# A DLRM tower on one core: stages moved to other steps, the last step written out, and an unused product in some steps

## The chip, the cores and the metric

One core of a Trainium2 chip runs the whole kernel. The metric is the device time of one execution in microseconds; smaller is better. Before the change three runs took 228.23, 228.64 and 229.38, so the median is 228.64.

## What is computed

512 samples go through a recommendation tower. Each sample has 256 dense features and 26 ids, one for each of 26 tables; the tables lie one behind the other in one array.

```python
e = stack([tbl_f[ids[:, f]] for f in range(26)], axis=1)       # 512 x 26 x 64
x = layer_norm(dense @ Wd.T, gd, bd)                           # 512 x 128
y = layer_norm(einsum('bnd,ed->bne', e, Ws), gs, bs)           # 512 x 26 x 128
y = layer_norm(einsum('bne,pn->bep', y, Wsi), gsi, bsi)        # 512 x 128 x 32
T = concatenate([x[:, None, :], swapaxes(y, 1, 2)], axis=1)    # 512 x 33 x 128
Z = einsum('bnd,bmd->bnm', T, T)                               # 528 pairs below the diagonal
z = layer_norm(Z[:, TRIL_I, TRIL_J] @ Wl.T, gl, bl)[:, :384]   # of 512 columns
h = relu(concatenate([z, dense], 1) @ W_top1 + b_top1)         # 512 x 512
h = relu(h @ W_top2 + b_top2)                                  # 512 x 256
out = h @ W_top3                                               # 512 x 1
```

All of it is in float32.

## The kernel before, in words

The batch is cut into four rounds of 128 samples, and a round into eight groups (GROUPS), so that there are 32 steps (STEPS); step s brings in group s. A group has four tiles of gathered rows, or two where s mod 8 is 2, 5 or 7. Each engine runs its own program of steps, written out by hand in one order, and semaphores tie them together; nothing is scheduled at run time, and each engine works strictly down its list.

The work of one group:

- GpSimd gathers its rows by indirect DMA (L308), one DMA a tile.
- PE turns the gathered tiles (turn_gathers, L373) into a bank of ps_u; ScalarE copies them out (copy_gathers, L613); PE multiplies by Ws (project, L383) into ps_u, which has two halves used in turn.
- ScalarE squares and sums (square_u, L619) and takes the root (root_u, L627); VectorE inverts and scales into u_norm (L835, L843).
- One step later (MIX = 1) PE mixes the 26 features into 32 (mix_features, L395) in ps_y, which has no second half. VectorE shifts it out (shift_y, L851), ScalarE squares it (square_y, L633), VectorE sums it (sum_y, L858), ScalarE takes the root (root_y, L638), VectorE inverts and scales into rows (L862, L868).
- Two steps later (PAIR = 2) PE makes the pair products of 16 samples (pairs, L409) in the one bank ps_z; ScalarE copies ps_z into z_raw (copy_z, L656) three times a round, and place_x (L644) writes the dense row of a round's samples into rows.

The work of a whole round, once its pairs are there, is laid over the steps of the next round. A constant tells by how many steps a stage stands behind the round's first step: VectorE's 32 x 32 turns of z_raw (turn_z, L887) at GROUPS+1 and +2; PE's turn of the pairs (turn_pairs, L416) and ScalarE's copies of it (copy_pairs, L662) at +2 and +3; the interaction layer (interaction_layer, L423, chunks of 512 columns) at +4 and +5; its statistics (stats_l, L892, and root_l, L667) and scaling (scale_l, L901) at +5; its turn on PE (turn_layer, L430) and the scaled copy on ScalarE (L673) at +6; the top layers (top1, L447, in two halves; relu1, L681; top2, L458; relu2, L687) at +7, +8 and +9. All these stages of PE share the one bank ps_p. The order on PE within a step is

```python
turn_gathers(s)
other_stages(s)
project(s)
mix_features(s - MIX)
pairs(s - PAIR)
```

and on ScalarE copy_gathers(s) stands at the head of a step, root_y(s - 1) near its end; of the statistics' step root_l stands ahead of root_y. On VectorE the order is shift_y(s - 1), invert_u(s), scale_u(s), sum_y(s - 1), then stats_l and turn_z where they are due, then invert_y(s - 1), scale_y(s - 1), then scale_l.

The last step of PE is written out, because two groups and the whole last round's pairs, layer and top are left over then; ScalarE and VectorE run two more steps of the loop with nothing new. PE makes the output of the first 384 samples late in it (L495), into ps_p, and ScalarE copies it out (L748) before ps_p is used for the last round's turned layer (late_turn_layer, L437). The one store of the 512 outputs is SP's (L295).

Of the kernel before, what the change touches and what calls it, by code (L numbers as in the profile page):

```python
# [8 lines left out]
B = 512  # L9
NF = 26  # L10
D = 64
E = 128
# [3 lines left out]
H1, H2 = 512, 256  # L16
# [3 lines left out]
BT = 128  # L20
# [20 lines left out]
MIX = 1  # L41
PAIR = 2
STEPS = ROUNDS * GROUPS
# [51 lines left out]
def dlrm_tower(nc, tbl, ids, base, ident, vecs, bs_row, ws_t, wsi_rows, places, slots, dense_t, wd_t, wl_chunks, picks, w1, w2, out):  # L95
# [4 lines left out]
    with ctx:  # L100
# [157 lines left out]
        def late_turn_bank(n):  # L258

            return (ps_u[:, 0, 0, :, :], ps_u[:, 0, 1, :, :], ps_p[:, :].rearrange("p (k e) -> p k e", e=E))[n].rearrange(  # L260
                "p k e -> p (k e)")

# [9 lines left out]
        def _(sp):  # L272
# [20 lines left out]

            sp.wait_ge(out_copied, 2)
            sp.dma_start(out, y_out[:, :]).then_inc(stored, 16)  # L295
# [17 lines left out]
        def _(pe):  # L313
# [148 lines left out]
            def late_top1_dense(chunks):  # L462

                pe.wait_ge(u_scaled, STEPS)
                if chunks[-1] > 1:
                    pe.wait_ge(y_shifted, STEPS)
                    pe.wait_ge(z_copied, len(Z_COPIES) * ROUNDS)
                for c in chunks:
# [23 lines left out]

            def output(b0, b1):
                for k in range(H2 // 128):
                    mm = nc.tensor.matmul(ps_p[0:1, b0:b1], col("w3", k), h2[:, k, b0:b1],  # L495
                                          start=(k == 0), stop=(k == H2 // 128 - 1))
                mm.then_inc(out_mm, 1)

            def other_stages(s):
                for r, chunks in due_of(s, TURN_PAIRS):  # L500
                    if chunks != (4,):
                        pe.wait_ge(zt_copied, len(TURN_PAIRS) * r + 1)
                    elif r > 0:
# [3 lines left out]
                    turn_pairs(r, chunks, ps_p[:, :])  # L507
                for r, chunks in due_of(s, LAYER):
                    pe.wait_ge(zt_copied, len(TURN_PAIRS) * (r + 1))
                    interaction_layer(r, chunks, ps_p[:, :])  # L510
# [7 lines left out]
            def step(s):  # L518
                turn_gathers(s)
                other_stages(s)  # L520
                project(s)
                if live(s - MIX):
                    mix_features(s - MIX)
                if live(s - PAIR):
                    pairs(s - PAIR)
                if s == 0:
# [14 lines left out]
                if s == 9:  # L541
                    place_sums(4)

            pe.wait_ge(ident_in, 16)
# [6 lines left out]
            s = STEPS - 1  # L551
            turn_gathers(s)
            mix_features(s - 1)
            project(s)
            pairs(s - 2)
            other_stages(s)
# [6 lines left out]
            for n, chunks in enumerate(LATE_TURNS[:2]):  # L563
                turn_pairs(LAST, chunks, late_turn_bank(n))
            pe.wait_ge(zt_copied, len(TURN_PAIRS) * LAST + 1)
            interaction_layer(LAST, LATE_TURNS[0], ps_y[:, 1, :])
            pe.wait_ge(h2_ready, LAST)
            turn_pairs(LAST, LATE_TURNS[2], late_turn_bank(2))
            for n, chunks in enumerate(LATE_TURNS[1:]):
                pe.wait_ge(zt_copied, len(TURN_PAIRS) * LAST + n + 2)  # L570
# [9 lines left out]
            output(BT * LAST, B)  # L580

        @block.scalar
        def _(act):
# [74 lines left out]
            def copy_pairs(r, n, chunks, bank):  # L658
                act.wait_ge(z_turned, len(TURN_PAIRS) * r + n + 1)
                wait(act, l_mm, r)  # L660
# [43 lines left out]
            def step(s):  # L704
                if live(s):
                    copy_gathers(s)
                for r, chunks in due_of(s, TURN_PAIRS):
                    copy_pairs(r, 0 if chunks == (4,) else 1, chunks, ps_p[:, :])
                if live(s):
                    square_u(s)  # L710
                    root_u(s)
                if due(s, RELU1) and live(s):
                    relu1(round_at(s, RELU1))
# [4 lines left out]
                if due(s, TURN_L):  # L718
                    scale_l(round_at(s, TURN_L), ps_p[:, :])
                if live(s - PAIR) and (s - PAIR) % BANKS in Z_LAST:  # L720
                    copy_z(s - PAIR)
                if live(s - MIX):
                    root_y(s - MIX)
                if due(s, RELU1) and not live(s):
                    relu1(LAST - 1)
                if due(s, TOP2) and live(s):
                    relu2(round_at(s, TOP2))
                if s == 0:
# [11 lines left out]
            for s in range(STEPS + PAIR):  # L740
                step(s)
            copy_pairs(LAST, 0, LATE_TURNS[0], late_turn_bank(0))
            relu2(LAST - 1)
            copy_pairs(LAST, 1, LATE_TURNS[1], late_turn_bank(1))
            copy_pairs(LAST, 2, LATE_TURNS[2], late_turn_bank(2))
            root_l(LAST)
            act.wait_ge(out_mm, 1)
            nc.scalar.copy(y_out[:, 0:BT * LAST], ps_p[0:1, 0:BT * LAST]).then_inc(out_copied, 1)  # L748
            late_scale_l(0)
# [3 lines left out]
            late_relu2(0)  # L753
            act.wait_ge(out_mm, 2)
            nc.scalar.copy(y_out[:, BT * LAST:], ps_p[0:1, BT * LAST:]).then_inc(out_copied, 1)

        @block.vector
        def _(dve):
# [113 lines left out]
            def turn_z(r, part):  # L872

                if part == Z_ORDER[0]:
                    dve.wait_ge(z_copied, len(Z_COPIES) * (r + 1))
                    wait(dve, z_turned, len(TURN_PAIRS) * r)
                elif part == "sums":
# [48 lines left out]
            def step(s):  # L926
                if live(s - MIX):
                    shift_y(s - MIX)
                if live(s):
                    invert_u(s)  # L930
                    scale_u(s)
                if live(s - MIX):
# [27 lines left out]
            place_wsi()  # L960
            for s in range(STEPS + PAIR):
                step(s)
            for part in Z_ORDER:
                turn_z(LAST, part)
# [3 lines left out]
            late_relu1(1)  # L968
            late_relu1(3)
            late_relu2(1)  # L970

# [117 lines left out]
```

## Time and profile before

| | before |
|---|---|
| median of three runs | 228.64 us (228.23 to 229.38) |
| profiled execution, own time | 230.58 us |
| its span, first to last instruction | 228.8 us |
| mean granted TensorE clock | 0.828 |
| PE busy | 168.8 us (74%), 2144 matmuls |
| VectorE busy | 126.8 us (55%) |
| ScalarE busy | 100.5 us (44%) |
| GpSimd busy | 101.5 us (44%) |

The durations below come from the one profiled execution. Its span is what lies between its first and its last instruction; its own time is 1.8 us more and stands 0.8% above the median of the three runs. A matmul in float32 shows as two instructions, so a product with 512 columns is two rows of the profile, called two passes here. PE's clock is granted at one of two rates, 2.4 GHz (1.00 in the profile) or 1.2 GHz (0.50). Up to 40 us the profile shows 1.00, as it does where it recorded no change of the clock; the durations of the matmuls there are those of the lower rate.

### The profile page before, as it was taken

What the parts mean: (1) busy time and instruction counts of PE and PEld (TensorE: products, weight loads), DVE (VectorE), ACT (ScalarE), POOL (GpSimd) and SP (SyncE); (2) the same over time, 40 slices, a digit from 0 to 9 for tenths busy, and PEclk for the clock granted to TensorE, in tenths of its full rate; (3) what the DMA queues carried; (4) which work ended last, traced back from release to release, by engine and by line L of the source; (5) the groups of instructions that cost most, each with busy time, mean ns of one, the idle gap of its engine ahead of it and who ended that gap; (6) DMA issues with size and microseconds to landing.
All of it is one profiled execution on the core that took longest, in us unless ns stands there. A gap on an engine that the chain in (4) does not pass through costs nothing.

```text
span 228.8 us, 5494 instructions
## 1 busy us (share of the span) xinstructions
PE 168.8 (74%) x2144; PEld 130.9 (57%) x2144; DVE 126.8 (55%) x292; ACT 100.5 (44%) x406; POOL 101.5 (44%) x108
## 2 busy tenths in 40 slices
PE   0477797968777796569845994679746983799985
PEld 0366775436635663469734853668635642699454
DVE  3436945687574477353675456346674575556241
ACT  2034544465443454344663454246664451724222
POOL 2777777777777777774763475330000000000000
PEclk9999999997555599578985599599985796779999
DMA  4326174111111111110110010000000000000000
GB/s 121 110 76 242 43 258 118 29 28 23 30 25 29 26 24 32 23 33 18 26 29 9 17 27 17 17 14 3 0 4 1 3 0 3 0 3 0 0 3 0
DMA packets 5302, 8.37 MB, mean 37 GB/s; under 512 B 2400, under 2 KB 3100, under 8 KB 5021
## 3 DMA queue, kind: packets, MB, share of 16 engines
q0 software_dynamic: 3328, 3.41, 6.6%
q1 hardware_dynamic: 1949, 4.61, 6.2%
q8 instruction: 17, 0.28, 0.5%
q14 instruction: 8, 0.07, 0.1%
HBM read 8.01 MB, written 0.00 MB: 35 GB/s over the span
## 4 chain that ended last, share of the span: by engine, by line
PE 58%; DVE 19%; ACT 11%; issue 7%; DMA 2%; POOL 1%; SPq 0%; DVEq 0%; ACTq 0%
PE ps_y L395 14%; PE ps_u L383 11%; PE ps_p L447 7%; PE ps_p L423 6%; DVE y L851 5%; DVE y_var L858 4%; DVE z L887 4%; PE ps_z L409 3%; ACT y_sq L633 3%; PE ps_u L373 2%; ACT u_sq L619 2%; PE ps_p L416 2%; PE ps_y L423 2%; PE ps_p L354 2%; PE ps_p L458 2%
## 5 line engine op out<-in xcount | busy, mean ns | idle before, releaser
L308 POOL DMA_INDIRECT emb<-tbl,idx x104 | 101.3, 974 | 50.1 <-issue 29.9
L851 DVE SCALAR_TENSOR_TENSOR y<-ps_y,vec,shift 128x512 f32<-128x512 f32 x32 | 24.0, 751 | 60.2 <-PE ps_y L395 60.2
L619 ACT ACTIVATE u_sq<-ps_u 128x128 f32<-128x128 f32 x104 | 27.4, 276 | 43.3 <-PE ps_u L383 43.3
L395 PE MATMUL ps_y<-wsi,u_norm 64*128 64x96 f32 (+3 forms) x512 | 44.0, 328 | 0.7 <-DVE u_norm L843 0.7
L395 PEld LDWEIGHTS ps_y<-wsi,u_norm 64*128 64x128 f32 x512 | 43.6, 252 | 1.1 <-DVE u_norm L843 1.0
L383 PE MATMUL ps_u<-ws_c,emb_t 64*128 64x128 f32 x208 | 27.6, 391 | 11.2 <-ACT emb_t L613 11.0
L383 PEld LDWEIGHTS ps_u<-ws_c,emb_t 64*128 64x128 f32 x208 | 19.8, 257 | 22.7 <-ACT emb_t L613 18.5
L633 ACT ACTIVATE y_sq<-y 128x512 f32<-128x512 f32 x32 | 20.2, 630 | 25.3 <-DVE y L851 23.3
L858 DVE TENSOR_REDUCE y_var<-y_sq 128x16 f32<-128x512 f32 x32 | 21.8, 680 | 3.8 <-ACT y_sq L633 3.8
L868 DVE TENSOR_TENSOR rows<-y,y_rstd 128x512 f32<-128x512 f32 x32 | 22.2, 692 | 1.3 <-DVE y_rstd L862 0.2
L619 ACT ACTIVATION_READ_ACCUMULATOR u_sq<-ps_u 128x1 f32 x104 | 21.3, 205 | 0.0
L843 DVE TENSOR_TENSOR u_norm<-ps_u,u_rstd 128x512 f32<-128x512 f32 (+1 forms) x32 | 18.9, 591 | 1.1
L409 PE MATMUL ps_z<-rows 128*32 128x33 f32 x1024 | 17.6, 219 | 0.4 <-DVE rows L868 0.4
L638 ACT ACTIVATE y_std<-y_var,eps 128x16 f32<-128x16 f32 x32 | 9.8, 306 | 16.1 <-DVE y_var L858 16.1
L373 PE MATMUL ps_u<-identity,emb 128*128 128x128 f32 x52 | 16.2, 385 | 0.5 <-DMA emb<-tbl,idx 0.4
L416 PE MATMUL ps_p<-identity,z 128*128 128x128 f32 x17 | 4.9, 406 | 15.8 <-DVE z L887 7.0
L423 PE MATMUL ps_p<-wl,z_t 128*128 128x512 f32 x30 | 15.9, 663 | 0.0
L409 PEld LDWEIGHTS ps_z<-rows 128*32 128x32 f32 x1024 | 13.7, 130 | 3.4 <-DVE rows L868 0.6
L613 ACT COPY emb_t<-ps_u 128x256 f32<-128x256 f32 (+1 forms) x32 | 10.2, 320 | 10.4 <-PE ps_u L373 10.1
L447 PE MATMUL ps_p<-l_t,w_top 128*128 128x128 f32 x72 | 12.1, 313 | 3.5 <-ACT l_t L673 3.5
L862 DVE RECIPROCAL y_rstd<-y_std 128x16 f32<-128x16 f32 x32 | 7.9, 248 | 10.8 <-ACT y_std L638 10.8
L416 PEld LDWEIGHTS ps_p<-identity,z 128*128 128x128 f32 x17 | 2.9, 198 | 18.1 <-issue 8.3
(107 smaller groups left out, 183.1 us busy)
## 6 DMA issues: line engine op xcount, KB each, us to landing
emb<-tbl,idx POOLq DMA_INDIRECT x104, 2.4
wl<-wl_chunks SPq DMA_DIRECT2D x1, 1280.0 KB, 5.5
w_top<-w SPq DMA_DIRECT2D x1, 1280.0 KB
dense<-dense_t SPq DMA_DIRECT2D x1, 512.0 KB, 4.1
w_top<-w SPq DMA_DIRECT2D x1, 512.0 KB
pick<-picks SPq DMA_DIRECT2D x1, 255.0 KB, 2.9
wsi_raw<-wsi_rows SPq DMA_DIRECT2D x1, 208.0 KB, 2.5
wd<-wd_t SPq DMA_DIRECT2D x1, 128.0 KB, 2.7
```

What stands on the lines that cost most here:

```text
L308: pool.indirect_dma_start(emb[:, k, :], None, tbl, bass.IndirectOffsetOnAxis(ap=idx[:, g:g + 1], axis=0),).then_inc(gathered[q], 16)
L373: mm = nc.tensor.transpose(ps_u[:, g % 2, 0, 2 + i, :], emb[:, k:k + 2, :].rearrange("p k d -> p (k d)"), identity[:, :])
L383: mm = nc.tensor.matmul(ps_u[:, g % 2, half, i, :], emb_t[rows_of, g % 2, i, :], ws_c[rows_of, :], start=True, stop=True)
L395: mm = nc.tensor.matmul(ps_y[:, w, lo:hi], u_norm[rows_of, tile, :], wsi[rows_of, tt, b0:b1, :], start=(n == 0), stop=(n == len(parts) - 1 ...
L409: mm = nc.tensor.matmul(ps_z[32 * quarter:32 * quarter + 32, z_cols(bb)], rows[:, b, 2:P + 2], rows[:, b, 0:P + 1], start=True, stop=True)
L423: mm = nc.tensor.matmul(bank, z_t[:, c, :], wl[:, c, :], start=(c == FIRST), stop=(c == FINAL))
L447: mm = nc.tensor.matmul(ps_p[:, BT * c:BT * (c + 1)], w_top1[:, k, 128 * c:128 * (c + 1)], l_t[:, k, :] if kd < 0 else dense[:, kd, BT * r ...
L619: a = nc.scalar.activation(u_sq[:, g % 2, k, :], ps_u[:, g % 2, k % 2, k // 2, :], ACT.Square, accum_out=u_var[:, g % 2, k:k + 1])
L633: nc.scalar.activation(y_sq[:, g % 2, :, :], y[:, g % 2, :, :], ACT.Square).then_inc(y_squared, 1)
L851: nc.vector.scalar_tensor_tensor(y[:, g % 2, :, :].rearrange("e (w b) p -> e w (b p)", w=2), ps_y[:, :, 0:BANK_B // 2 * P], col("gs"), shi ...
L858: nc.vector.tensor_reduce(y_var[:, g % 2, :], y_sq[:, g % 2, :, :], AX.X, ALU.add).then_inc(y_summed, 1)
L868: nc.vector.tensor_tensor(rows[:, b0:b0 + BANK_B, 2:P + 2], y[:, g % 2, :, :], y_rstd[:, g % 2, :].unsqueeze(2).broadcast_to([128, BANK_B, ...
```

## The change

PAIR goes from 2 to 3, so a group's pairs come one step later, and on PE they move from the end of a step to right behind turn_gathers. With it place_x and the copies of ps_z move by a step. Both parts of the pairs' turn come in one step at GROUPS+4, the first into a free bank of ps_u, for whose copy project then waits; the first two chunks of the layer come behind the mixing of that step, the other three ahead of the projection of the next. The turned layer moves from +6 to +7, top1 to +8 and +9, relu1 to +9, top2 to +11. On ScalarE copy_z and the copies of the pairs now stand behind copy_gathers, relu2 behind these, scale_l ahead of square_y, root_l behind root_y, relu1 at the step's end. The place of turn_z on VectorE is not changed. At the end of steps 0 to 3, and from step 8 on of the steps with s mod 8 of 2, 6 or 7, PE multiplies 512 columns of dense by the identity into a bank of ps_u that project overwrites (keep_warm); nothing reads the product. The outputs of the first 256 samples are made in step 29, the next 128 in the tail; the last step of ScalarE and VectorE is written out too, and PE's is put in another order. Cut to its core:

```diff
-PAIR = 2
+PAIR = 3
-TURN_PAIRS = {GROUPS + 2: (4,), GROUPS + 3: (0, 1, 2, 3)}
+TURN_PAIRS = GROUPS + 4
+TURNS = (4,), (0, 1, 2, 3)
-LAYER = {GROUPS + 4: (4, 2), GROUPS + 5: (3, 0, 1)}
+LAYER1, LAYER2 = GROUPS + 4, GROUPS + 5
+LAYERS = (4, 2), (3, 0, 1)
 STATS = GROUPS + 5
-TURN_L = STATS + 1
-TOP1 = {TURN_L + 1: (0, 1), TURN_L + 2: (2, 3)}
-RELU1 = TURN_L + 2
-TOP2 = RELU1 + 1
+TURN_L = GROUPS + 7
+TOP1 = {GROUPS + 8: (0, 1), GROUPS + 9: (2, 3)}
+RELU1 = GROUPS + 9
+TOP2 = GROUPS + 11
+EARLY_OUT = BT * (LAST - 1)
+OUT_STEP = STEPS - 3
+WARM = 0, 1, 2, 3
+QUIET = 2, 6, 7
...
             def project(g):
                 pe.wait_ge(emb_copied, g + 1)
+                if due(g, TURN_PAIRS):
+                    pe.wait_ge(zt_copied, len(TURNS) * round_at(g, TURN_PAIRS) + 1)
+                if g == OUT_STEP + 1:
+                    pe.wait_ge(out_copied, 1)
...
+            def keep_warm(g):
+                wait(pe, u_scaled, g - 1)
+                nc.tensor.matmul(spare_bank(g), identity[:, :], dense[:, 0, :], start=True, stop=True)
...
+            def step(s):
+                turn_gathers(s)
+                if live(s - PAIR):
+                    pairs(s - PAIR)
+                stages_ahead_of_projection(s)
+                project(s)
+                if live(s - MIX):
+                    mix_features(s - MIX)
+                stages_behind_mixing(s)
...
             s = STEPS - 1
             turn_gathers(s)
+            pairs(s - 3)
+            turn_layer(LAST - 1, ps_p[:, :])
+            project(s)
             mix_features(s - 1)
-            project(s)
             pairs(s - 2)
-            other_stages(s)
             mix_features(s)
+            top1(LAST - 1, (0, 1, 2))
             pairs(s - 1)
-            other_stages(s + 1)
-            late_top1_dense((0, 1))
             pairs(s)
-            other_stages(s + 2)
+            top1(LAST - 1, (3,))
+            late_top1_dense((0, 1, 3))
...
-            pe.wait_ge(h2_ready, LAST)
...
-            late_top1_dense((2, 3))
-            output(0, BT * LAST)
-            pe.wait_ge(out_copied, 1)
+            top2(LAST - 1)
+            late_top1_dense((2,))
+            pe.wait_ge(h2_ready, LAST)
             late_turn_layer()
             late_top1()
+            output(ps_y[0:1, 1, EARLY_OUT:BT * LAST], EARLY_OUT, BT * LAST)
             late_top2()
...
         def _(act):
             def step(s):
+                copy_gathers(s)
+                if live(s - PAIR) and (s - PAIR) % BANKS in Z_LAST:
+                    copy_z(s - PAIR)
+                if due(s, TURN_PAIRS):
+                    r = round_at(s, TURN_PAIRS)
+                    copy_pairs(r, 0, TURNS[0], spare_bank(s))
+                    copy_pairs(r, 1, TURNS[1], ps_p[:, :])
+                if s == OUT_STEP + 1:
+                    act.wait_ge(out_mm, 1)
+                    nc.scalar.copy(y_out[:, 0:EARLY_OUT], spare_bank(s)[0:1, 0:EARLY_OUT]).then_inc(out_copied, 1)
+                if due(s, TOP2):
+                    relu2(round_at(s, TOP2))
+                square_u(s)
+                root_u(s)
+                if due(s, TURN_L):
+                    scale_l(round_at(s, TURN_L), ps_p[:, :])
                 if live(s - MIX):
                     square_y(s - MIX)
+                    root_y(s - MIX)
                 if due(s, STATS):
                     root_l(round_at(s, STATS))
+                if due(s, RELU1):
+                    relu1(round_at(s, RELU1))
...
-                if s % GROUPS == PAIR - 1 and live(s):
+                if s % GROUPS == PAIR - 1:
                     place_x(s // GROUPS)
```

## Rows read from the trace of the kernel before

**Rows 1.** The page, part 4: the chain that ended last, by engine.
```profile
PE 58%; DVE 19%; ACT 11%; issue 7%; DMA 2%; POOL 1%; SPq 0%; DVEq 0%; ACTq 0%
```

**Rows 2.** Timeline, VectorE: L851 in steps 5, 13, 14, 21, 29, 31 (start, us).
```profile
43.57 0.75 DVE L851 SCALAR_TENSOR_TENSOR y<-ps_y,vec,shift 128x512 f32<-128x512 f32 x1 [1.28 <-PE ps_y L395]
...
88.75 0.75 DVE L851 SCALAR_TENSOR_TENSOR y<-ps_y,vec,shift 128x512 f32<-128x512 f32 x1 [0.95 <-PE ps_y L395]
...
97.81 0.75 DVE L851 SCALAR_TENSOR_TENSOR y<-ps_y,vec,shift 128x512 f32<-128x512 f32 x1 [3.77 <-PE ps_y L395]
...
139.38 0.75 DVE L851 SCALAR_TENSOR_TENSOR y<-ps_y,vec,shift 128x512 f32<-128x512 f32 x1 [0.95 <-PE ps_y L395]
...
187.18 0.75 DVE L851 SCALAR_TENSOR_TENSOR y<-ps_y,vec,shift 128x512 f32<-128x512 f32 x1 [0.96 <-PE ps_y L395]
...
199.81 0.74 DVE L851 SCALAR_TENSOR_TENSOR y<-ps_y,vec,shift 128x512 f32<-128x512 f32 x1
```

**Rows 3.** The chain in order of time, steps 6 to 8 (start, us, what).
```profile
46.58 0.71 PE ps_u L383 x8
47.30 0.86 PE ps_y L395 x16
...
52.75 0.76 DVE y L851
...
55.13 0.36 ACT emb_t L613
...
55.53 1.23 PE ps_u L383 x8
56.76 1.68 PE ps_y L395 x16
```

**Rows 4.** Timeline: the layer's statistics and its turn in steps 29 and 30.
```profile
190.18 0.29 ACT L667 ACTIVATE l_std<-mean_var,eps 128x1 f32<-128x1 f32 x1 [1.58 <-DVE mean_var L895]
...
192.52 0.90 PE L430 MATMUL ps_p<-identity,l_norm 128*128 128x128 f32 x3 [4.63 <-DVE l_norm L901]
```

**Rows 5.** The chain in order of time: pieces of PE at 2.4 GHz.
```profile
84.89 2.58 PE ps_p L423 x6
...
105.73 0.39 PE ps_z L409 x32
...
106.49 2.23 PE ps_p L447 x20
...
112.05 2.02 PE ps_p L458 x16
```

**Rows 6.** Timeline: relu1, the last z copy, the turns, place_x and scale_y.
```profile
110.79 1.12 ACT L681 ACTIVATE h<-ps_p,vec 128x128 f32<-128x128 f32 x4
...
116.90 0.36 ACT L656 COPY z_raw<-ps_z 128x264 f32<-128x264 f32 x1
...
117.68 1.29 DVE L887 STREAM_TRANSPOSE z<-z_raw 128x256 f32<-128x256 f32 x2
...
118.52 0.43 ACT L644 COPY rows<-x_t 128x128 f32<-128x128 f32 x1
...
119.49 0.69 DVE L868 TENSOR_TENSOR rows<-y,y_rstd 128x512 f32<-128x512 f32 x1
```

**Rows 7.** Stages: us, busy PE, PEld, DVE, ACT, POOL, granted clock, DMA share, GB/s.
```profile
116.20:119.40 3.20, 0.00 (x0) 0.00 (x0) 3.10 (x9) 2.22 (x8) 2.25 (x3) 0.89 0.10 22
118.80:132.20 13.40, 10.44 (x119) 8.26 (x120) 7.39 (x18) 5.64 (x24) 5.12 (x6) 0.50 0.06 13
126.80:132.20 5.40, 5.40 (x61) 4.30 (x61) 2.14 (x5) 2.98 (x13) 2.37 (x3) 0.50 0.06 12
149.50:151.00 1.50, 0.00 (x0) 0.01 (x1) 1.08 (x2) 1.50 (x6) 1.05 (x2) 1.00 0.00 0
```

**Rows 8.** Timeline: the first output and its copy in the tail.
```profile
218.11 1.45 PE L495 MATMUL ps_p<-h,vec 128*1 128x384 f32 x4
...
219.60 0.47 ACT L748 COPY y_out<-ps_p 1x384 f32<-1x384 f32 x1 [1.02 <-PE ps_p L495]
```

More of the change, by code:

```diff
@@ L491, in late_top2, with output, stages_ahead_of_projection @@
                             mm.then_inc(late_h2_mm, 1)
-            def output(b0, b1):
+            def output(row, b0, b1):
                 for k in range(H2 // 128):
-                    mm = nc.tensor.matmul(ps_p[0:1, b0:b1], col("w3", k), h2[:, k, b0:b1],
-                                          start=(k == 0), stop=(k == H2 // 128 - 1))
+                    mm = nc.tensor.matmul(row, col("w3", k), h2[:, k, b0:b1], start=(k == 0), stop=(k == H2 // 128 - 1))
                 mm.then_inc(out_mm, 1)
[L499 to L503, printed above, removed]
+            def keep_warm(g):
+                wait(pe, u_scaled, g - 1)
+                nc.tensor.matmul(spare_bank(g), identity[:, :], dense[:, 0, :], start=True, stop=True)
+            def stages_ahead_of_projection(s):
+                if due(s, TURN_PAIRS):
+                    r = round_at(s, TURN_PAIRS)
+                    if r > 0:
                         pe.wait_ge(h2_ready, r)
@@ L516, in other_stages, with stages_behind_mixing @@
                     top2(round_at(s, TOP2))
-            def step(s):
-                turn_gathers(s)
-                other_stages(s)
-                project(s)
[L522 to L525, printed above, removed]
+            def stages_behind_mixing(s):
+                if due(s, LAYER1):
+                    r = round_at(s, LAYER1)
+                    pe.wait_ge(zt_copied, len(TURNS) * (r + 1))
+                    interaction_layer(r, LAYERS[0], ps_p[:, :])
                 if s == 0:
@@ L542, in step @@
                     place_sums(4)
+                if s == OUT_STEP:
+                    pe.wait_ge(h2_ready, LAST - 1)
+                    pe.wait_ge(u_scaled, s)
+                    output(spare_bank(s + 1)[0:1, 0:EARLY_OUT], 0, EARLY_OUT)
+                if s in WARM or s >= GROUPS and s % GROUPS in QUIET:
+                    keep_warm(s + 1)
+            def step(s):
[7 more added lines that the diff above has]
+                stages_behind_mixing(s)
             pe.wait_ge(ident_in, 16)
@@ L579, in _ @@
                 pe.wait_ge(h2_part[c], 1)
-            output(BT * LAST, B)
+            output(ps_p[0:1, BT * LAST:], BT * LAST, B)
         @block.scalar
@@ L704, in step @@
             def step(s):
[L705 to L713, printed above, removed]
+                copy_gathers(s)
+                if live(s - PAIR) and (s - PAIR) % BANKS in Z_LAST:
+                    copy_z(s - PAIR)
+                if due(s, TURN_PAIRS):
+                    r = round_at(s, TURN_PAIRS)
+                    copy_pairs(r, 0, TURNS[0], spare_bank(s))
[9 more added lines that the diff above has]
+                    scale_l(round_at(s, TURN_L), ps_p[:, :])
                 if live(s - MIX):
                     square_y(s - MIX)
+                    root_y(s - MIX)
                 if due(s, STATS):
                     root_l(round_at(s, STATS))
[L718 to L727, printed above, removed]
+                if due(s, RELU1):
+                    relu1(round_at(s, RELU1))
                 if s == 0:
@@ L736, in step @@
                     copy_weights_of_sums()
-                if s % GROUPS == PAIR - 1 and live(s):
+                if s % GROUPS == PAIR - 1:
                     place_x(s // GROUPS)
-            for s in range(STEPS + PAIR):
+            for s in range(STEPS - 1):
                 step(s)
-            copy_pairs(LAST, 0, LATE_TURNS[0], late_turn_bank(0))
-            relu2(LAST - 1)
[L744 to L748, printed above, removed]
+            s = STEPS - 1
+            copy_gathers(s)
+            square_u(s)
+            root_u(s)
+            copy_z(s - 2)
+            scale_l(LAST - 1, ps_p[:, :])
+            square_y(s - 1)
+            root_y(s - 1)
+            square_y(s)
+            root_y(s)
+            copy_z(s)
+            relu1(LAST - 1)
+            for n, chunks in enumerate(LATE_TURNS):
+                copy_pairs(LAST, n, chunks, late_turn_bank(n))
+            root_l(LAST)
+            relu2(LAST - 1)
             late_scale_l(0)
@@ L875, in turn_z @@
                     dve.wait_ge(z_copied, len(Z_COPIES) * (r + 1))
-                    wait(dve, z_turned, len(TURN_PAIRS) * r)
+                    wait(dve, z_turned, len(TURNS) * r)
                 elif part == "sums":
@@ L960, in _ @@
             place_wsi()
-            for s in range(STEPS + PAIR):
+            for s in range(STEPS - 1):
                 step(s)
+            s = STEPS - 1
+            shift_y(s - 1)
+            invert_u(s)
+            scale_u(s)
+            sum_y(s - 1)
+            shift_y(s)
+            invert_y(s - 1)
+            scale_y(s - 1)
+            sum_y(s)
+            invert_y(s)
+            scale_y(s)
             for part in Z_ORDER:
```

42 lines of the change are left out of this document (22 added, 20 removed).

## The prediction

> **What bounds the kernel now.** I read four views in turn: the page's chain of work, the timeline, the chain in order of time, and the stages (windows) with their granted clock. The chain that ended last is 58% PE, 19% DVE and 11% ACT [rows 1]: once per step the path passes through all three, so no engine's busy share is the bound, and I count steps instead. The marker of step s is the start of L851 in it, which stands right behind the last matmul of mix(s-1) [rows 2]; the place of a step is s mod 8. Six of the 31 markers stand in the rows. Marker 5 comes at 43.57; markers 5 to 13 take 45.18 us, 13 to 21 50.63, 21 to 29 47.80, and from marker 29 to the end of the span of 228.8 are 41.62.
>
> The chain in order of time gives what a step must take [rows 3]. Behind marker 7 (52.75) come L851 and, on ACT and DVE, the square, the sum and the root; then ACT copies the turned gathers (55.13, 2.38 later) and the projection starts (55.53, 2.78 later). At 2.4 GHz a projection of four tiles (0.71) and the mixing (0.86) put the next marker at 2.78 + 0.71 + 0.86 + 0.03 = 4.38; at 1.2 GHz, with 1.23 and 1.68, at 5.72. For two tiles I take 4.07, an estimate: a copy of 0.27 for 0.36, and a projection shorter by 0.22. Five steps of four tiles and three of two make 34.1 for a round, 16.5 below what markers 13 to 21 take. The largest part of the excess is one stall: step 14 takes 9.06, since PE stands 4.63 idle ahead of L430 for l_norm ([rows 4], the same stall in step 30) and does the rest of that step at 1.2 GHz.
>
> **The change, place by place.** I lay out each gap between two mixings: PE needs the stages in it, and ACT's copy of the gathers can't come before 2.38. Prices at 2.4 GHz are those of [rows 5]: pairs 0.39 and turned gathers 0.37 (105.73 to 106.49 for both; 0.26 the turn of two tiles, an estimate), 20 passes of the top layer 2.23, six passes of L423 2.58 (0.43 each), 16 passes of top2 2.02. First all at 2.4 GHz, times from marker to marker:
>
> Into place 6 the turned layer no longer stands ahead of the projection. What is late next is the variance's root: L667 still stands on ACT ahead of the copy of the gathers. It starts 3.00 behind marker 29 [rows 4]; the copy follows 0.20 later, and 0.36 + 0.04 + 0.71 + 0.86 + 0.03 make 5.20, against the 9.06 of step 14. Into place 7 PE has filler, turn, pairs and the layer's turn, about 2.0, under ACT's cover: 4.07. Into place 0 scale_l (three instructions) stands ahead of the square, but PE has more: 0.86 + 0.37 + 0.39 + 2.23 = 3.85, and with projection and mixing 5.42. Into place 1: 0.37 + 0.39 + 2.23, so 4.57.
>
> Into place 2 the change adds a wait. L887 keeps its place on DVE, but its last z copy now comes on ACT in the next step, behind relu1 (1.12) and the copy of the gathers: 2.38 + 1.12 + 0.27 + 0.36 = 4.13 behind the marker. Queued behind it on DVE are the reciprocal, L868 and the next L851, and from the first L887 to the end of L868 are 2.50 (117.68 to 120.18) [rows 6]: 6.65. Into place 3 another: place_x (0.43) moves to the end of ACT's step of place 2, and on PE pairs and behind them top2 and the projection stand behind it: 2.37 + 0.43 + 0.39 + 2.0 + 0.71 + 0.86 = 6.74 with the semaphores. Into place 4 the copy of one turned chunk (the size of a two-tile copy: 0.27) stands ahead of the projection: 4.64. Into place 5 both parts of the layer now share one gap, ten passes: 4.27 + 0.26 + 0.39 = 4.92, with projection and mixing 6.26. The sum of a round is 43.54.
>
> The filler is a product of 512 columns in two passes. The nearest row is L423, 0.43 a pass: 0.86 [rows 5]. It costs that on PE in the gap into place 0 and nothing into 7 and 3, where ACT's chain and the wait for place_x cover it; without cover it would be 0.86 more, twice that at 1.2 GHz. The Trainium skill, in "TensorE: Matmul & The Clock Gate", section "Back-to-back issue gap", has 512 columns take some 216 ns at the full rate; two passes would then be 0.43, and the two steps in which it lies on the path would be 0.9 shorter in all. The measured pass differs by a factor of two, and the sum goes by it.
>
> **The low clock.** The trace shows PE idle for 3.20 us from 116.20, and the granted clock then at 0.50 (1.2 GHz) from 118.80 to 132.20, of which PE worked 10.44. It rose when PE had worked without a pause from 126.80. But 1.50 idle from 149.50 left it at 1.00 [rows 7]. In the new order PE idles 2.9 into place 6 (0.73 to 3.6), 3.1 into place 2 and again into place 3, and 1.7 into place 4. So the clock should still fall twice a round for certain and a third time more often than not. After each, PE has work without a pause for 6 us or more, as it had for 5.4 before the clock rose at 132.20. Low work runs at half rate; I take some 3.5 to 7 us of it each time, an estimate around those 5.4, and so half as much lost, less slack: 1.8 into 6 and 7, 2.5 into 3, 1.4 into 4 and 5 (2.3 by six in ten). A round then takes 43.54 + 5.7 = 49.2. Bounds: 43.5 with no fall; 54.3 if low through all of the gaps into 3, 4 and 5 (second rival).
>
> Head, to marker 5: the filler behind steps 0 to 3 adds 1.72 each at 1.2 GHz, 0.9 of it bare in the first, more in the third; but PE has hardly a pause from step 2 on, so the clock should rise one or two steps sooner than at step 4, at 1.33 a step (5.72 - 4.38). Net -1.3, bounds -3 and +2.5. First round, 5 to 13: its steps 7 to 10 have little on PE and ran low before; place 2 has no relu1, place 3 no top2 yet; my steps add up to 45.5. From marker 29: 5.20 + 0.35 (the early output's copy, ahead of project(30)) + 0.4 low, then 5.2 for step 31, against 12.63 to marker 31: -1.5. Behind it the output of 384 columns and its copy (1.45, 0.47), behind which L437 waited [rows 8], leave the path; top2 (2.02) comes there in their place, having left the stretch ahead; the small new output adds 0.45. I take -1.9, bounds -4 and +0.5: 38.2 in all.
>
> DMA: the gathers need PE's turns, which come earlier in each step, and SP's last store waits for three copies where two came; both are at nothing, since DMA has 2% and POOL 1% of the chain [rows 1]; a gather that came late would be paid in full.
>
> **Sum.** 42.3 + 45.5 + 49.2 + 49.2 + 38.2 = 224.4 for a span of 228.8. The profiled execution took 230.58, 1.8 about its span and 0.8% above the median of 228.64: (224.4 + 1.8) / 230.58 x 228.64 = 224.3.
>
> **Rivals.** *The filler holds the clock.* No fall from marker 3 on: 41.5 to marker 5, 39.5 to 13, 43.5 twice, 36.7: 204.7, and as a median 204.8. The Trainium skill, same page, Part 1, has the low rate as the default that activity lifts, and by that rule the filler would bring this. For it: the clock stayed up over 1.50 idle. Against it: none of the three idle stretches of about 3 us has a filler in it; the one into place 3 comes behind it. *The low clock meets the long gaps* (the slower side). If the fall at place 2 lasts through pairs, top2, layer and all, into 5 takes near twice 6.26 (4.3 over the 1.4 counted) and into 3 0.8 more; the rounds come to 54.3, 5.1 more, three times, a span of 239.7: 239.5 as a median. It decides from 1.4 a round more than my 49.2. For it: ten passes of L423 in one gap are the densest work, and the idle into place 4 lies just ahead of them. Against: pairs and top2 have been dense work for long enough by then. *The gain is given back.* What places 6 and 7 win (some 5 a round) goes to the waits into 2 and 3 and to 4 and 5, whose prices I took from the cheaper cases: 228.6.
>
> **How the numbers follow.** Forecast 0.50, filler holds 0.15, low clock in the long gaps 0.20, given back 0.15. A measurement of this kernel can tell about 0.5% (1.1 us). Of the forecast's 0.50, 0.44 lie faster, 0.04 same and 0.02 slower; with the filler's 0.15 and 0.04 of the last case, faster is 0.63; with 0.07 of the last case same is 0.11; the second rival's 0.20 and the last 0.04 make slower 0.26. The forecast's own range is 217 to 230. To hold 8 in 10 it reaches to 210 toward the held clock and 234 toward the low one.
>
> **What would show it.** Right: L430 with hardly any idle ahead of it; L851 of place 2 held by DVE, with L887 held by z_raw; L409 of place 3 held by place_x; steps of some 6.2 into place 5; two low stretches a round. Wrong: PEclk at 9 throughout (first rival), or low digits under the layer's passes (second); copies of the gathers that wait for their turn on PE, which I have covered.

## The result, and the profile after

| | before | after |
|---|---|---|
| median of four runs each | 229.01 us | 218.43 us (217.53 to 221.87) |
| ratio | | 0.9563, interval 0.9506 to 0.962 |
| profiled execution, own time | 230.58 us | 221.87 us |
| its span | 228.8 us | 220.1 us |
| mean granted clock | 0.828 | 0.837 |
| PE busy | 168.8 us | 175.4 us |

The change makes the kernel 4.4% faster; I had forecast 1.9% (224.3). The profiled execution is the longest of the four, so what the trace shows is the low end of the gain. A ratio that is given with an interval leaves out executions more than 1.5% above the fastest of their kernel, so it need not be the ratio of the medians beside it.

The chain of work that ended last, by engine, on the page of the changed kernel (compare [rows 1]):

```profile
PE 65%; DVE 14%; ACT 9%; issue 7%; DMA 2%; SPq 1%; ACTq 0%; DVEq 0%
```

PE's share rose from 58 to 65% and the other two fell: more of the path is now PE's own work. The markers, the start of shift_y (now L893) in steps 5, 13, 14, 21, 29 and 31, from VectorE's timeline (compare [rows 2]):

```profile
41.42 0.75 DVE L893 SCALAR_TENSOR_TENSOR y<-ps_y,vec,shift 128x512 f32<-128x512 f32 x1 [0.55 <-PE ps_y L409]
...
87.58 0.75 DVE L893 SCALAR_TENSOR_TENSOR y<-ps_y,vec,shift 128x512 f32<-128x512 f32 x1 [4.19 <-PE ps_y L409]
...
92.78 0.75 DVE L893 SCALAR_TENSOR_TENSOR y<-ps_y,vec,shift 128x512 f32<-128x512 f32 x1 [0.59 <-PE ps_y L409]
...
135.07 0.75 DVE L893 SCALAR_TENSOR_TENSOR y<-ps_y,vec,shift 128x512 f32<-128x512 f32 x1 [2.92 <-PE ps_y L409]
...
182.77 0.75 DVE L893 SCALAR_TENSOR_TENSOR y<-ps_y,vec,shift 128x512 f32<-128x512 f32 x1 [4.57 <-PE ps_y L409]
...
193.13 0.75 DVE L893 SCALAR_TENSOR_TENSOR y<-ps_y,vec,shift 128x512 f32<-128x512 f32 x1 [1.31 <-PE ps_y L409]
```

Differences of these starts, and of the other markers, give the two tables on which the rest goes. First the span in five pieces, with two kernels of the experiments beside it (e1, after without the product, and e3, before with it; one trace each):

| us | forecast | before | after | after without the product | before with the product |
|---|---|---|---|---|---|
| to marker 5 | 42.3 | 43.57 | 41.42 | 43.03 | 43.36 |
| 5 to 13 | 45.5 | 45.18 | 46.16 | 43.71 | 40.68 |
| 13 to 21 | 49.2 | 50.63 | 47.49 | 49.75 | 47.52 |
| 21 to 29 | 49.2 | 47.80 | 47.70 | 49.36 | 47.38 |
| 29 to the end | 38.2 | 41.62 | 37.33 | 40.45 | 40.36 |
| span | 224.4 | 228.8 | 220.1 | 226.3 | 219.3 |

Then the steps 14 to 21 and 22 to 29 by place, marker to marker; the forecast's column is its sum at 2.4 GHz:

| into place | forecast, 2.4 GHz | before | after | after without the product | before with the product |
|---|---|---|---|---|---|
| 6 | 5.20 | 9.06, 9.04 | 5.20, 5.20 | 5.78, 6.47 | 9.04, 9.05 |
| 7 | 4.07 | 7.97, 6.39 | 4.80, 4.80 | 5.15, 5.15 | 6.39, 6.38 |
| 0 | 5.42 | 4.50, 4.50 | 5.60, 5.60 | 6.38, 6.74 | 5.41, 5.41 |
| 1 | 4.57 | 5.30, 5.30 | 4.65, 4.65 | 4.64, 4.65 | 5.30, 5.30 |
| 2 | 6.65 | 6.69, 5.48 | 6.46, 6.46 | 6.45, 6.45 | 6.68, 6.68 |
| 3 | 6.74 | 7.38, 7.38 | 9.66, 8.21 | 8.60, 8.78 | 5.66, 5.65 |
| 4 | 4.64 | 5.26, 5.25 | 4.69, 4.70 | 4.68, 4.69 | 4.58, 4.45 |
| 5 | 6.26 | 4.47, 4.46 | 6.43, 8.08 | 8.07, 6.43 | 4.46, 4.46 |

Two more traces of the changed kernel (r1 and r2 below) tell what of this is the kernel and what the one execution. Their steps into 0, 1, 2 and 4 agree with the table within 0.1. Into 6 the three traces have 5.20 to 6.47, into 7 4.08 to 4.83, into 3 6.87 to 9.66, and into 5 either 6.43 or 8.0 to 8.1; r1 and r2 have rounds of 46.50, 45.80, 48.43 and 47.66. So where the low clock falls changes from execution to execution.

Into place 6 the timeline of the changed kernel has the root (L699), the projection behind it (L397) and, a step later, the layer's turn (L444), to be held against [rows 4]:

```profile
90.57 0.29 ACT L699 ACTIVATE l_std<-mean_var,eps 128x1 f32<-128x1 f32 x1 [0.52 <-DVE mean_var L937]
...
91.18 0.71 PE L397 MATMUL ps_u<-ws_c,emb_t 64*128 64x128 f32 x8 [2.89 <-ACT emb_t L645]
...
95.49 0.78 PE L444 MATMUL ps_p<-identity,l_norm 128*128 128x128 f32 x3
```

The root comes 2.99 behind marker 13 (3.00 was read from before), the layer's turn has no idle ahead of it where it had 4.63, and the idle of 2.89 that remains is ended by the copy of the gathers. Into places 2 and 3 the same timeline shows both added waits:

```profile
111.86 1.31 DVE L929 STREAM_TRANSPOSE z<-z_raw 128x256 f32<-128x256 f32 x2 [1.84 <-ACT z_raw L688]
...
114.29 0.75 DVE L893 SCALAR_TENSOR_TENSOR y<-ps_y,vec,shift 128x512 f32<-128x512 f32 x1
...
116.67 0.41 ACT L676 COPY rows<-x_t 128x128 f32<-128x128 f32 x1
...
117.18 0.67 PE L423 MATMUL ps_z<-rows 128*32 128x33 f32 x32 [2.00 <-issue]
117.78 3.78 PE L472 MATMUL ps_p<-h,w_top 128*128 128x128 f32 x16
```

VectorE waits 1.84 for the z copy and goes over to L893 with no idle left; pairs start 0.10 behind place_x, after 2.00 idle, and top2 then takes 3.78 where [rows 5] had 2.02. That is the low clock, as the stages of the changed kernel show (columns as in [rows 7]):

```profile
88.30:91.10 2.80, 0.00 (x0) 0.00 (x0) 2.52 (x9) 1.47 (x4) 1.90 (x3) 1.00 0.11 23
92.80:96.10 3.30, 3.30 (x38) 1.63 (x38) 2.71 (x6) 1.67 (x7) 2.55 (x3) 0.51 0.13 30
96.40:113.30 16.90, 13.73 (x232) 11.93 (x231) 9.51 (x20) 10.85 (x46) 12.94 (x14) 0.99 0.12 29
113.50:123.50 10.00, 8.00 (x72) 6.52 (x72) 4.71 (x10) 2.87 (x12) 6.50 (x7) 0.51 0.12 25
```

The clock falls behind the idle into place 6 for 3.3 us and behind that into place 2 for 10; the 2.00 idle ahead of pairs (to 117.18) lies inside the second. What PE does in the first of them stands in the chain in order of time:

```profile
92.74 2.00 PE ps_u L516 x2
...
99.19 2.43 PE ps_p L461 x20
```

The unused product (L516) takes 2.00 of the 3.3 low microseconds, in a gap that PE does not fill, and top1 (L461) runs at the high clock behind it.

### The profile page after: what moved, and what is told of

Same layout as the page of the kernel before. It is cut to its first block, busy times and chain, and to the rows that moved or that the text cites. A ratio compares the mean times of both kernels' runs of the same rounds, so it can differ in the third digit from the quotient of the medians.

```text
span 220.1 us, 5553 instructions
## 1 busy us (share of the span) xinstructions
PE 175.4 (80%) x2172; PEld 127.3 (58%) x2172; DVE 126.5 (57%) x293; ACT 101.2 (46%) x406; POOL 102.0 (46%) x108
## 4 chain that ended last, share of the span: by engine, by line
PE 65%; DVE 14%; ACT 9%; issue 7%; DMA 2%; SPq 1%; ACTq 0%; DVEq 0%
PE ps_y L409 14%; PE ps_u L397 10%; PE ps_p L437 8%; PE ps_u L516 7%; DVE y L893 5%; PE ps_p L461 5%; DVE y_var L900 5%; PE ps_z L423 4%; PE ps_p L472 4%; ACT y_sq L665 3%; ACT emb_t L645 2%; PE ps_u L383 2%; PE ps_y L437 2%; DMA dense<-dense_t 2%; PE ps_p L331 2%
## 5 line engine op out<-in xcount | busy, mean ns | idle before, releaser
L893 DVE SCALAR_TENSOR_TENSOR y<-ps_y,vec,shift 128x512 f32<-128x512 f32 x32 | 24.0, 749 | 49.7 <-PE ps_y L409 49.5
L397 PE MATMUL ps_u<-ws_c,emb_t 64*128 64x128 f32 x208 | 24.0, 347 | 26.3 <-ACT emb_t L645 19.8
L409 PE MATMUL ps_y<-wsi,u_norm 64*128 64x96 f32 (+3 forms) x512 | 38.6, 298 | 1.0 <-DVE u_norm L885 1.0
L409 PEld LDWEIGHTS ps_y<-wsi,u_norm 64*128 64x128 f32 x512 | 37.8, 221 | 1.1 <-DVE u_norm L885 1.1
L397 PEld LDWEIGHTS ps_u<-ws_c,emb_t 64*128 64x128 f32 x208 | 17.1, 222 | 33.6 <-ACT emb_t L645 29.2
L665 ACT ACTIVATE y_sq<-y 128x512 f32<-128x512 f32 x32 | 20.2, 630 | 19.7 <-DVE y L893 19.5
L516 PE MATMUL ps_u<-dense,identity 128*128 128x512 f32 x24 | 21.5, 992 | 0.0
L423 PE MATMUL ps_z<-rows 128*32 128x33 f32 x1024 | 16.8, 213 | 5.7 <-issue 4.8
L383 PEld LDWEIGHTS ps_u<-identity,emb 128*128 128x128 f32 x52 | 7.9, 173 | 17.0 <-issue 16.2
L437 PE MATMUL ps_p<-wl,z_t 128*128 128x512 f32 x30 | 17.4, 718 | 0.0
L383 PE MATMUL ps_u<-identity,emb 128*128 128x128 f32 x52 | 14.1, 339 | 0.0
L929 DVE STREAM_TRANSPOSE z<-z_raw 128x256 f32<-128x256 f32 x16 | 10.3, 641 | 6.2 <-ACT z_raw L688 5.9
```

The source lines that it names most:

```text
L383: mm = nc.tensor.transpose(ps_u[:, g % 2, 0, 2 + i, :], emb[:, k:k + 2, :].rearrange("p k d -> p (k d)"), identity[:, :])
L409: mm = nc.tensor.matmul(ps_y[:, w, lo:hi], u_norm[rows_of, tile, :], wsi[rows_of, tt, b0:b1, :], start=(n == 0), stop=(n == len(parts) - 1 ...
L423: mm = nc.tensor.matmul(ps_z[32 * quarter:32 * quarter + 32, z_cols(bb)], rows[:, b, 2:P + 2], rows[:, b, 0:P + 1], start=True, stop=True)
L437: mm = nc.tensor.matmul(bank, z_t[:, c, :], wl[:, c, :], start=(c == FIRST), stop=(c == FINAL))
L516: nc.tensor.matmul(spare_bank(g), identity[:, :], dense[:, 0, :], start=True, stop=True)
L665: nc.scalar.activation(y_sq[:, g % 2, :, :], y[:, g % 2, :, :], ACT.Square).then_inc(y_squared, 1)
```

## The experiments

Each kernel ran beside the kernel before on the same chip; medians of the two, and the ratio with its interval where one could be given (else the ratio of the medians).

| run | edit | us | before | ratio |
|---|---|---|---|---|
| e1 | after, no product | 228.02 | 230.0 | 0.9877 (0.9809 to 0.9946) |
| e2 | after, product in steps 0 to 3 only | 222.31 | 230.0 | 0.9696 (0.9593 to 0.9799) |
| e3 | before, with the product | 222.16 | 230.0 | 0.966 |
| r3 | e3 again | 223.08 | 230.9 | 0.9733 (0.9621 to 0.9845) |
| r1 | after again | 220.51 | 228.09 | 0.967 |
| r2 | after, a third time | 221.12 | 230.9 | 0.961 (0.9489 to 0.9731) |
| e4 | after, place_x early | 212.57 | 230.0 | 0.924 |
| e5 | after, product also at places 1 and 5 | 220.49 | 228.09 | 0.967 |
| e6 | after, relu1 and z turns later | 216.27 | 228.09 | 0.948 |
| e7 | e4 and e6 | 207.60 | 228.09 | 0.9074 (0.9019 to 0.9129) |
| e8 | e7, layer in two gaps | 201.62 | 230.9 | 0.873 |
| e9 | e8, no product at place 7 | 201.80 | 230.9 | 0.8831 (0.8708 to 0.8954) |

### Moves or product: e1, e2, e3

e1 takes the unused product out of the changed kernel:

```diff
-WARM = 0, 1, 2, 3
-QUIET = 2, 6, 7
+WARM = ()
+QUIET = ()
```

> The changed kernel without the unused product in any step. Theory A (the gain is the moved stages': the step into place 6 fell from 9.06 to 5.20 us): 217 to 220 us, with the steps into places 6, 0, 1 and 2 as they are and the clock a little lower. Rival B (the filler's clock is the gain; my forecast had the low clock lose 5.7 us a round, the trace shows about 4): 223 to 227, mean granted clock under 0.82, the steps into 7, 0 and 3 longer by 1 to 2 us each, and the head (marker 5 at 41.42) later by 1 to 2.

The median of 228.02 lies past the upper end of both; by the ratio, 0.9877 of the 228.64 that the forecast started from is 225.8, inside rival B's numbers. So the moved stages alone give 1.2% (0.5 to 1.9), and the product is worth some 3% on top. Of rival B's signs the mean clock (0.811) and the later head (43.03) came as named. The place table shows more: into 6 and 7 0.3 to 1.3 us, into 0 0.8 and 1.1, into 3 nothing clear. The largest piece is in the table of the span: 3.1 us behind marker 29. The reason shows behind the idle into place 6, in the stages, the timeline and the chain of e1:

```profile
91.40:101.00 9.60, 8.71 (x112) 7.38 (x111) 5.78 (x12) 5.78 (x23) 7.21 (x8) 0.50 0.14 27
```

```profile
95.22 0.80 PE L397 MATMUL ps_u<-ws_c,emb_t 64*128 64x128 f32 x4 [0.89 <-ACT emb_t L645]
```

```profile
98.84 3.65 PE ps_p L461 x20
```

Without the product PE pauses for 0.89 ahead of the next projection, the low stretch is some 10 us long where it was 3.3, and top1 of place 0 still lies in it: 3.65 stands against 2.43 above for the same 20 passes. So the product does more than take low microseconds that would have been top1's; with it the low stretch is shorter. Behind the three idles into place 6 from marker 13 on, the rate stays low for 10 to 13 us each time in e1 and in e2 (the next run), and for at most some 7 us in the three traces of the changed kernel.

e2 keeps the product in the first four steps (`QUIET = ()`):

> The changed kernel with the unused product in steps 0 to 3 alone. If the filler pays only where the clock first rises, this is the same as the changed kernel (217 to 219.5) with marker 5 near 41.4; if it pays in the quiet steps, it lies half way or more to the kernel without any (221 to 225).

222.31, between e1 and the changed kernel. Its interval lies just below that of e1, so the product in the first four steps probably pays (to marker 5 the ten traces that have it in the new order take 40.35 to 42.34 us, e1 43.03); it overlaps with that of the changed kernel, so the times alone do not show that the product in the later steps pays. The traces do: from marker 13 to the end the two kernels without it take 139.6 (e1) and 138.3 us (e2), the three traces of the changed kernel 132.5, 129.9 and 133.4. In the head the step into 4 is 4.45 where e1 has 5.33: the clock rises sooner.

e3 puts the same product into the old order and changes nothing else:

```diff
+            def keep_warm(g):
+                wait(pe, u_scaled, g - 1)
+                nc.tensor.matmul(ps_u[:, g % 2, 1, :, :].rearrange("p k e -> p (k e)"), identity[:, :], dense[:, 0, :], start=True, stop=True)
...
                 if s == 9:
                     place_sums(4)
+                if s in WARM or s >= GROUPS and s % GROUPS in QUIET:
+                    keep_warm(s + 1)
```

> The kernel before with the same unused product at the end of the same steps, nothing else. Theory A: the old order's stalls stay (9 us into place 6), and the product lies ahead of other work on PE, so 227 to 231. Rival B: 222 to 226, with the first rise of the clock sooner than at 40 us and marker 5 below 42.

222.16, inside rival B's numbers though not in the way that it named: the head is no faster (43.36), and the 9.04 into place 6 stay as theory A has it. The steps into 8 and 9 are shorter (4.42 and 4.38 where before had 5.71 and 5.63), but there is no product between steps 3 and 10, and in the second trace of the same kernel (r3) they are 5.94 and 5.62; that part is chance. What both traces have is the step into 3 (5.65 and 5.66 for 7.38) and that into 4 (4.45 to 4.59 for 5.26), and behind marker 31 27.36 us for 28.99. In the chain of e3, step 19, into place 3, has the turn of the pairs, the projection and the mixing at the high clock:

```profile
120.36 0.63 PE ps_p L418 x4
120.98 0.65 PE ps_u L385 x8
121.63 0.86 PE ps_y L397 x16
```

and in that of the kernel before at the low one:

```profile
125.76 1.09 PE ps_p L416 x4
126.84 1.16 PE ps_u L383 x8
128.00 1.60 PE ps_y L395 x16
```

Into place 0 the product costs 0.9 (5.41 for 4.50), the price that the forecast gave it.

The changed kernel and e3 ran once more, on one chip:

> The changed kernel as it is, on one chip with the filler in the old order, for their difference. Theory A (moves and filler both count): 0.95 to 0.96 of the kernel before, 2 us or more below the filler in the old order. Rival B (the filler alone makes the gain): the two within 1 us of each other.

> The filler alone in the old order a second time: 0.965 to 0.975 of the kernel before under theory A, 0.95 to 0.96 under rival B.

221.12 and 223.08: the changed kernel lies 2.0 us below, and of the two theories this fits A, at its edge. The intervals overlap, so this pair alone does not settle it. With e1 the sum is consistent: the moves 1.2% alone, the product 2.7 to 3.4% alone, both 3.3 to 4.4%. r1, beside the next three:

> The changed kernel as it is, beside the three below on one chip: 0.950 to 0.965 of the kernel before, whatever the theory.

It came out at 0.967, a little above.

### The added waits: e4, e6, e7

e4 moves place_x on ScalarE to where it waits for the projection anyway:

```diff
                 if live(s - PAIR) and (s - PAIR) % BANKS in Z_LAST:
                     copy_z(s - PAIR)
+                if s % GROUPS == PAIR - 1:
+                    place_x(s // GROUPS)
...
-                if s % GROUPS == PAIR - 1:
-                    place_x(s // GROUPS)
```

> The changed kernel with the copy of the dense row (place_x) moved from the end of ScalarE's step to right behind the z copy, where ScalarE waits for the projection. My theory of the step into place 3: pairs, top2 and the projection stand behind place_x, PE idle 2.0 ahead of pairs, so without that wait the three steps into place 3 (9.66, 8.21, 5.63) fall by 1 to 4 us each: 209 to 215. Rival: something else holds them (the copy of the gathers, or the low clock comes anyway): under 1 us in all, 217 to 219.

212.57. The steps into place 3 (19 and 27) are 5.34 and 5.43 where they were 9.66 and 8.21, and step 11 4.39 for 5.63. The timeline of e4:

```profile
108.28 0.47 ACT L676 COPY rows<-x_t 128x128 f32<-128x128 f32 x1
...
111.88 0.67 PE L423 MATMUL ps_z<-rows 128*32 128x33 f32 x32
...
112.48 2.20 PE L472 MATMUL ps_p<-h,w_top 128*128 128x128 f32 x16
```

Pairs follow with no idle ahead of them, 1.0 behind marker 18 (110.88) where they had come 2.9 behind it, and top2 needs 2.20. The wait is gone. The clock still falls behind the idle into place 2, as the stages of e4 show, but PE works without a pause there, and top2 behind it is at the high clock:

```profile
109.60:112.60 3.00, 3.00 (x37) 1.46 (x37) 2.73 (x9) 0.71 (x2) 2.39 (x3) 0.50 0.18 34
```

e6 puts relu1 behind the z copy of the next step, and VectorE's z turns behind the scaling of rows:

```diff
-RELU1 = GROUPS + 9
+RELU1 = GROUPS + 10
...
+                if due(s, RELU1):
+                    relu1(round_at(s, RELU1))
                 if due(s, TOP2):
                     relu2(round_at(s, TOP2))
...
-                if due(s, RELU1):
-                    relu1(round_at(s, RELU1))
...
+                if live(s - MIX):
+                    invert_y(s - MIX)
+                    scale_y(s - MIX)
                 for r, parts in due_of(s, TURN_Z):
                     for part in parts:
                         turn_z(r, part)
-                if live(s - MIX):
-                    invert_y(s - MIX)
-                    scale_y(s - MIX)
```

> The changed kernel with relu1 one step later, behind the z copy, and VectorE's z turns behind the scaling of rows. My theory of the step into place 2 (L893 held by VectorE, which waits for a z copy behind relu1 and the copy of the gathers): the steps of 6.46 fall to 4.8 to 5.2, 3 to 5 us in all. Rival (the wait is only handed on to place 3, where pairs stand behind place_x): the steps into 3 grow by as much, under 1 us in all.

216.27 against 220.51. The steps into 2 fall from 6.46 to 5.00 and 4.99, and those into 3 do not grow (8.45, 8.40). The run makes two edits at once, and which of them does how much is not shown. In its timeline the z copy now stands ahead of relu1, and VectorE goes from the turns to L893 without a wait:

```profile
111.75 0.38 ACT L688 COPY z_raw<-ps_z 128x264 f32<-128x264 f32 x1
...
112.03 1.16 ACT L713 ACTIVATE h<-ps_p,vec 128x128 f32<-128x128 f32 x4
...
112.63 1.31 DVE L929 STREAM_TRANSPOSE z<-z_raw 128x256 f32<-128x256 f32 x2
...
114.17 0.74 DVE L893 SCALAR_TENSOR_TENSOR y<-ps_y,vec,shift 128x512 f32<-128x512 f32 x1
```

> The edits of the early place_x and of relu1 and the z turns together. If the two waits are apart, their gains add up: 0.90 to 0.915 of the kernel before. If they hide each other, or the shorter steps leave PE less idle time under which products and turns lay, it is no faster than the early place_x alone (0.92 to 0.93).

0.9074: the two gains add up (some 7 to 10 us in e4, by its ratio against those of the changed kernel, and 4.2 in e6; e7 lies 12.9 below the changed kernel beside it). Into 2 and 3 the steps are 4.99 and 4.63.

### More of the product: e5

e5 has the product in five places (`QUIET = 1, 2, 5, 6, 7`). At step 29 it overwrites the bank with the early output, so the first 256 outputs are replaced; the work is otherwise the same.

> The changed kernel with the unused product also at the end of the steps of places 1 and 5, so that it stands in the two gaps where PE idles 2.9 to 3.1 us (into 6 and into 2). Theory (the low clock starts in these two gaps): mean granted clock over 0.87, steps into 3 and into 5 shorter by 1 to 2 us where the low clock lay on them, 3 to 6 us in all against the changed kernel. Rival (the idle ahead of pairs, behind place_x, brings the low clock into 3 all the same, and the product of place 6 already covers 6 and 7): within 1 us of the changed kernel.

220.49 beside 220.51: the rival's time. The steps into 3 are still 8.79 and 6.87. In the first of them the clock falls all the same in the idle that follows the product of place 1, and pairs still wait behind the product of place 2, inside a low stretch of some 10 us; the stages and the timeline of e5:

```profile
110.40:120.00 9.60, 8.76 (x71) 7.07 (x72) 6.28 (x14) 2.74 (x11) 7.41 (x8) 0.50 0.11 26
```

```profile
110.48 0.80 PE L397 MATMUL ps_u<-ws_c,emb_t 64*128 64x128 f32 x4 [2.26 <-ACT emb_t L645]
...
116.06 0.67 PE L423 MATMUL ps_z<-rows 128*32 128x33 f32 x32 [0.76 <-issue]
```

So in this kernel a product pays where it stands between the idle and the work that would otherwise take the low clock, and not by being there.

### Further: e8, e9

e8 takes e7 and puts the layer's last two chunks behind the mixing of place 5:

```diff
-LAYERS = (4, 2), (3, 0, 1)
+LAYERS = (4, 2), (3,), (0, 1)
...
+                if due(s, LAYER2):
+                    interaction_layer(round_at(s, LAYER2), LAYERS[2], ps_p[:, :])
```

> The early place_x, relu1 and z turn edits, and of the layer's five chunks the last two behind the mixing of place 5 in place of ahead of its projection: PE idles 2.9 us there, and VectorE's statistics come 2.1 behind the marker anyway, after the four passes of 1.7. Theory (the gap into place 5 is PE's work): its step falls from 6.43 to 4.5, 5 to 6 us in all, 0.88 to 0.89 of the kernel before. Rival (the turn and the statistics come later behind these passes): the steps into place 6 grow by what place 5 wins, 0.90 to 0.91.

201.62, 12.7% below the kernel before by the medians, without an interval; e9, which has one product a round less, has 0.8831 with one. Steps 13 and 21 took 5.76 and 5.36 where e7 had 8.08 and 6.43, less than hoped; step 29, at 6.64 against 6.43, won nothing. In the trace of e9, with the same order of the layer, the three take 5.66, 5.53 and 5.40. The steps into 6 did not grow (5.20 and 5.21). The timeline of e8 has the four passes behind the mixing, and the idle ahead of the projection is 1.13 where the changed kernel had 2.89:

```profile
83.11 1.98 PE L437 MATMUL ps_p<-wl,z_t 128*128 128x512 f32 x4
...
86.83 0.71 PE L397 MATMUL ps_u<-ws_c,emb_t 64*128 64x128 f32 x8 [1.13 <-ACT emb_t L647]
```

e9 drops the product of place 7 as well (`QUIET = 2, 6`):

> The same without the filler of place 7, which lies on PE's path in the gap into place 0. Theory (that gap is PE's work, 0.86 too much): the steps into place 0 fall from 5.60 to 4.75, 2 us in all, below the kernel with it. Rival (the filler keeps top1 at the high clock): top1 runs at the low clock, the steps into 0 or 1 grow by 1 us or more, no faster.

201.80, the same. The step into 0 fell only to 5.33 and 5.34. Neither theory: top1 stays at the high clock, but it waits for the turned layer, which ScalarE copies out in three instructions (L707):

```profile
93.75 0.91 PE L461 MATMUL ps_p<-l_t,w_top 128*128 128x128 f32 x6 [0.59 <-ACT l_t L707]
```

## Why the prediction was wrong

The sign and the mechanism of the moves were right, the size of the whole was not: 1.9% forecast, 4.4% measured. By themselves the moves give 1.2% (0.5 to 1.9, e1).

The step that failed is the term "low clock", 5.7 us a round, and with it the price of the filler, "0.86 on PE in the gap into place 0 and nothing" elsewhere: the forecast took the product as work and not as something that changes how long the clock stays low. The rounds of the trace are 47.49 and 47.70, so 3.95 and 4.16 over the sum at 2.4 GHz; over the three traces of the changed kernel the mean is 3.7. Without the product in these steps (e1 and e2: 49.75, 49.36, 49.23, 48.63) it is 5.7. I had forecast the rounds without their product. By its parts:

- "1.8 into 6 and 7": with 0.18 in 0, 0.9 in both rounds of the trace and 1.0 as the mean of the three; without the product 2.9. The idle into 6 was there as forecast (2.89), and the clock fell with it; but with the product behind it the low stretch is 3.3 us long in the trace, where it is 10 to 13 without.
- "2.5 into 3": 2.9 and 1.5, as a mean 1.8, and 1.9 without the product. "1.4 into 4 and 5": 0.2 and 1.9, as a mean 1.0, and 1.0 without. Both were priced too high, and the part into 6, 7 and 0 without the product too low; that the total of 5.7 fits e1 and e2 so well is luck.

At the high clock the moves stood nearly to the digit: 5.20 into 6 (5.20), 6.46 into 2 (6.65), 4.65 into 1 (4.57), 5.60 into 0 (5.42), 4.69 into 4 (4.64), 6.43 into 5 where the clock was high (6.26). Of the idles 2.89, 3.17 and 1.67 into 6, 2 and 4 came as forecast (2.9, 3.1, 1.7); that into 3 was 2.00 and not 3.1. (The terms given for 3 add up to 6.76, not 6.74; nothing hangs on it.) e4 shows that the wait named for place 3 was real, undone by one edit; e6 undoes that for place 2, by two edits at once; and in e8 splitting the ten passes of the one gap shortens two of its three steps. In the trace the head, 41.42 for 42.3, and the piece from marker 29, 37.33 for 38.2, were each 0.9 better; with the rounds' 1.7 and 1.5, and 0.7 the other way in the first round, that makes the 4.3 between the spans. Over the three traces the two rounds make 4.0 of 5.0, the end 0.8, the head 0.3, the first round nothing. The rest of the gap is that the profiled execution stands 1.6% above its median, where the forecast went by the 0.8% of before.

The -1.9 behind marker 31 came out (26.97 for 28.99, so -2.0), but not for the reason given. The old order with the product (e3), at 1.00 throughout, needs hardly more there than the new order:

```profile
191.94:219.30 27.36, 23.71 (x254) 18.20 (x252) 11.54 (x27) 8.93 (x28) 0.00 (x0) 1.00 0.01 1
```

```profile
193.13:220.10 26.97, 22.59 (x250) 17.95 (x248) 11.58 (x28) 9.05 (x26) 0.00 (x0) 1.00 0.01 1
```

The first row is e3 from marker 31 on, the second the changed kernel. So the outputs that left the path and the new order of the last step give at most 0.4 (the old order still has its last projection behind that marker), and the clock the other 1.6; without the product the new order takes 28.75 (e1) and 28.94 (e2). That the sum was right here is luck.

The rivals: *the filler holds the clock* had the right agent and the wrong extent. The product pays some 3%, but the mean clock is 0.837 in the trace and the falls stay; 204.8 never came near. *The low clock meets the long gaps* happened in one round of two (8.08 into place 5, and once in each of the other two traces), at 1.8 us over the sum, 0.4 over the 1.4 counted and not 4.3. *Given back* describes the round from marker 21 to 29, where the trace gains 0.1 us over before (47.70 for 47.80); the places are 2, 3 and 5, and e7 and e8 took it back, 12.9 us (220.51 to 207.60) and 19.5 (221.12 to 201.62, each beside the changed kernel on its chip).

## What to carry to other kernels

When a stage moves, read what each engine's list then has ahead of the next step's first link: here small pieces of work on ScalarE (a copy of 0.41, a relu of 1.1, a z copy of 0.41), with the place of VectorE's z turns, held as much as the change had won. A product that nobody reads can be worth its time where PE comes out of a long idle and the next real work would run at the low clock, if it stands between the two in a gap that another engine covers; ahead of the idle it was worth nothing here. So price such a filler both ways: as work on PE, and as what it does to the low stretch that it lies in. And where a fall of the clock lies differently in each execution, read more than one trace of a kernel before a step's time is put down to an edit: the steps into 8 and 9 of e3 and r3 differ by 1.2 to 1.5 us with the same kernel.

## What the runs showed of the hardware

The granted clock falls behind an idle stretch of PE or already within it, in the same trace. After 2.80 us without a matmul (88.30 to 91.10) a projection and a mixing of the changed kernel still ran at 1.00, and the rate was 0.51 only from 92.80; the chain has them as

```profile
91.18 0.71 PE ps_u L397 x8
91.89 0.85 PE ps_y L409 x16
```

In the idle stretch a round later into place 2 it was 0.50 more than a microsecond before PE's next matmul:

```profile
156.00:159.00 3.00, 0.00 (x0) 0.00 (x0) 1.47 (x4) 2.09 (x8) 0.00 (x0) 0.74 0.00 0
157.80:159.00 1.20, 0.00 (x0) 0.00 (x0) 0.00 (x0) 1.20 (x7) 0.00 (x0) 0.50 0.00 0
```

So the first work behind an idle stretch of about 3 us may go at full rate or not, and a kernel can't count on it. Of the low stretches read here those that PE worked through without a pause were some 3.3 us long (after from 92.80, e4 from 109.60), and those in which it paused some 10 us, with pauses of 0.89 (e1 from 91.40), 0.76 (e5 from 110.40) or 2.00 us (after from 113.50). These are single stretches, not a rule.
